# Scores of a clustered feed-forward layer: fp32 products in place of high and low parts, and an even spread of the score chunks

### What is the reference?

```python
# x: (32, 128, 2048); B = 32 batches of 128 channels, H = 2048; 64 clusters
agg_w = jnp.einsum('bk,koi->boi', att, cond_weight[..., 0])     # att from a small MLP of cond_128
agg_b = att @ bias_k
y = jnp.einsum('boi,bih->boh', agg_w, x) + agg_b[:, :, None]    # then rows of y: (4096, 2048)

dots = softmax(y @ centroids.T / 0.1, axis=-1)                  # the scores
hits = dots > 0.01
query_sel = jnp.any(hits, axis=1)
cluster_sel = jnp.any(hits, axis=0)
row_sel = cluster_sel[assignments]
dense = y @ weight.T + bias
out = x + jnp.where(query_sel[:, None] & row_sel[None, :], dense, 0)
```

### Which lines change?

The dots of a pair are copied out of PSUM whole, as fp32, where they were split in a high and a low part. The turning is then one fp32 product for each batch in place of two fp32r ones. The turned dots are copied whole too, and the mixing is one fp32 product for each batch with `agg_w` itself in place of two with its parts; the high and low parts of `agg_w` are still made, for the mixing of the dense product. On VectorE the subtractions that made the low parts go, and one addition over the scores. `agg_w` gets a ring of four buffers.

In the tables, the first 16 chunks of the scores stand 3 steps apart (steps 12 to 57; before, 12 to 47), the other 48 stand 3 or 4 apart up to the same last step 238 (before, 4 apart from step 50). The sum of X for units 8 to 31 of the first two phases is placed at most 6 steps behind the end of the unit four before it; it was 2 or 5. All steps that hang on `SCORED` move with it.

```diff
--- before.py
+++ after.py
@@ -92,7 +92,9 @@
...
 Z_LO_AT = after(2, 6)
-X_SUM_AT = {at: n + 4 for at, n in after(2, 5).items() if n >= 4}
+
+X_SUM_AT = {min(END[n] + 6, END[n + 1]): n + 4 for n in range(4, EARLY - 4)}
+X_SUM_AT.update({at: n + 4 for at, n in after(2, 5).items() if n >= EARLY - 4})
 X_SUM_AT.update({9: 2, 12: 3, 25: 4, 26: 5, 33: 6, 35: 7})
@@ -140,7 +142,7 @@
...
 
-DOTS = [12 + 38 * i // 16 if i < 16 else 4 * i - 14 for i in range(4 * UNITS)]
+DOTS = [12 + 3 * i if i < 16 else 60 + 178 * (i - 16) // 47 for i in range(4 * UNITS)]
 DOTS_AT = {at: i for i, at in enumerate(DOTS)}
@@ -296,16 +298,14 @@
...
         att_bc = sb_early("att_bc", [P, B * K], F32)
-        agg_w = sb_early("agg_w", [P, P], F32)
+        agg_w = sb_early("agg_w", [P, AGG_RING, P], F32)
         h1 = sb_early("h1", [P, B], F32)
...
         att_diag = sb_early("att_diag", [B, B * K], F32)
-        dt_hi = sb_early("dt_hi", [P, 2 * P], F32R)
-        dt_lo = sb_early("dt_lo", [P, 2 * P], F32R)
-        xc = sb_early("xc", [P, 2, 2, NC], F32R)
+        dots = sb_early("dots", [P, 2 * P], F32)
+        xc = sb_early("xc", [P, 2, NC], F32)
         stacked = sb_early("stacked", [P, NC], F32)
-        stacked_r = sb_early("stacked_r", [P, NC], F32R)
         c_sum = sb_early("c_sum", [P, NC], F32)
@@ -337,7 +337,7 @@
...
         xc_ps = e_ps[:, 1, 0:2 * NC].rearrange("p (b c) -> p b c", b=2)
-        sc_ps = e_ps[:, 1, P:3 * P].rearrange("p (b c) -> p b c", b=2)
+        sc_ps = e_ps[:, 1, P:2 * P].rearrange("p (b c) -> p b c", b=2)
         csum_ps = e_ps[:, 1, 3 * P:3 * P + NC]
...
...
@@ -792,17 +788,17 @@
...
 
-            def split_dots(pair):
+            def copy_dots(pair):
                 act.wait_ge(dx_used, 4 * pair + 4)
...
                     act.wait_ge(xc_made, pair)
-                nc.scalar.copy(dt_hi[:, :], dots_ps).then_inc(dt_hi_ready, 1)
-
-            def split_xc(pair):
+                nc.scalar.copy(dots[:, :], dots_ps).then_inc(dots_ready, 1)
+
+            def copy_xc(pair):
                 act.wait_ge(xc_made, pair + 1)
...
                     act.wait_ge(scores_made, pair)
-                nc.scalar.copy(xc[:, :, 0, :], xc_ps).then_inc(xc_hi_ready, 1)
+                nc.scalar.copy(xc[:, :, :], xc_ps).then_inc(xc_ready, 1)
 
@@ -845,9 +841,9 @@
...
                 if at in DT_AT:
-                    split_dots(DT_AT[at])
+                    copy_dots(DT_AT[at])
                 if at in XC_AT:
-                    split_xc(XC_AT[at])
+                    copy_xc(XC_AT[at])
                 if at - 2 in HITS_AT:
@@ -1006,16 +1002,6 @@
...
 
-            def split_dots(pair):
-                dve.wait_ge(dt_hi_ready, pair + 1)
-                nc.vector.tensor_tensor(dt_lo[:, :], dots_ps, dt_hi[:, :].bitcast(F32),
-                                        ALU.subtract).then_inc(dt_lo_ready, 1)
-
-            def split_xc(pair):
-                dve.wait_ge(xc_hi_ready, pair + 1)
-                nc.vector.tensor_tensor(xc[:, :, 1, :], xc_ps, xc[:, :, 0, :].bitcast(F32),
-                                        ALU.subtract).then_inc(xc_lo_ready, 1)
-
             def find_hits(pair):
@@ -1024,12 +1010,9 @@
...
                     nc.vector.scalar_tensor_tensor(out=scores[:, i, :], in0=c_rowsum[:, :], scalar=agg_b[:, b + i:b + i + 1],
-                                                   in1=sc_ps[:, i, 0:NC], op0=ALU.mult,
-                                                   op1=ALU.add).then_inc(scores_begun, 1)
-                dve.wait_ge(scores_begun, 2 * pair + 2)
-                nc.vector.tensor_tensor(scores[:, :, :], scores[:, :, :], sc_ps[:, :, NC:2 * NC],
-                                        ALU.add).then_inc(scores_ready, 1)
-                dve.wait_ge(scores_ready, pair + 1)
+                                                   in1=sc_ps[:, i, :], op0=ALU.mult,
+                                                   op1=ALU.add).then_inc(scores_ready, 1)
+                dve.wait_ge(scores_ready, 2 * pair + 2)
                 nc.vector.tensor_reduce(row_max[:, :], scores[:, :, :], AX_X, ALU.max).then_inc(row_max_ready, 1)
@@ -1060,14 +1043,15 @@
...
                     dve.wait_ge(agg_ready, b)
-                nc.vector.tensor_reduce(agg_w[:, :], terms, AX_X, ALU.add).then_inc(agg_w_ready, 1)
+                if b >= AGG_RING:
+                    dve.wait_ge(scores_made, (b - AGG_RING) // 2 + 1)
+                nc.vector.tensor_reduce(agg_w[:, slot, :], terms, AX_X, ALU.add).then_inc(agg_w_ready, 1)
                 dve.wait_ge(agg_w_ready, b + 1)
...
                     dve.wait_ge(agg_out[slot], 16 * (b // AGG_RING))
-                    dve.wait_ge(scores_made, (b - AGG_RING) // 2 + 1)
-                nc.vector.tensor_copy(agg[:, slot, 0, :], agg_w[:, :]).then_inc(agg_hi_ready, 1)
+                nc.vector.tensor_copy(agg[:, slot, 0, :], agg_w[:, slot, :]).then_inc(agg_hi_ready, 1)
                 dve.wait_ge(agg_hi_ready, b + 1)
-                nc.vector.tensor_tensor(agg[:, slot, 1, :], agg_w[:, :], agg[:, slot, 0, :].bitcast(F32),
+                nc.vector.tensor_tensor(agg[:, slot, 1, :], agg_w[:, slot, :], agg[:, slot, 0, :].bitcast(F32),
                                         ALU.subtract).then_inc(agg_ready, 1)
@@ -1121,8 +1105,6 @@
...
                                             ALU.add).then_inc(c_sum_ready, 1)
-                    dve.wait_ge(stacked_ready, 2)
-                    nc.vector.tensor_copy(stacked_r[:, :], stacked[:, :]).then_inc(stacked_r_ready, 1)
                 if at == 14:
@@ -1146,12 +1128,8 @@
...
                     split_dots_x(DX_AT[at])
-                if at in DT_AT:
-                    split_dots(DT_AT[at])
                 if at in AGG_AT:
                     make_agg(AGG_AT[at])
-                if at in XC_AT:
-                    split_xc(XC_AT[at])
                 if at in HITS_AT:
@@ -1194,14 +1172,14 @@
...
         def _(pe):
-            def dots(i):
+            def add_dots(i):
                 pair, c = divmod(i, CHUNK)
...
                     else:
-                        pe.wait_ge(dt_lo_ready, pair)
+                        pe.wait_ge(dots_ready, pair)
                 for k in range(CHUNK):
@@ -1211,29 +1189,25 @@
...
             def turn_dots(pair):
-                pe.wait_ge(dt_lo_ready, pair + 1)
+                pe.wait_ge(dots_ready, pair + 1)
                 if pair == 0:
-                    pe.wait_ge(stacked_r_ready, 1)
+                    pe.wait_ge(stacked_ready, 2)
 
...
                 else:
-                    pe.wait_ge(scores_ready, pair)
+                    pe.wait_ge(scores_ready, 2 * pair)
                 if pair == RS_PAIR + 1:
...
                 for i in range(2):
-                    for part in (dt_hi, dt_lo):
-                        last = nc.tensor.matmul(xc_ps[:, i, :], part[:, i * P:(i + 1) * P], stacked_r[:, :],
-                                                start=(part is dt_hi), stop=(part is dt_lo))
+                    last = nc.tensor.matmul(xc_ps[:, i, :], dots[:, i * P:(i + 1) * P], stacked[:, :], start=True, stop=True)
                 last.then_inc(xc_made, 1)
...
             def mix_dots(pair):
-                pe.wait_ge(xc_lo_ready, pair + 1)
+                pe.wait_ge(xc_ready, pair + 1)
                 pe.wait_ge(agg_ready, 2 * pair + 2)
...
                     slot = (2 * pair + i) % AGG_RING
-                    nc.tensor.matmul(sc_ps[:, i, :], agg[:, slot, 0, :], xc[:, i, :, :].rearrange("p a c -> p (a c)"),
-                                     start=True, stop=False)
-                    last = nc.tensor.matmul(sc_ps[:, i, 0:NC], agg[:, slot, 1, :], xc[:, i, 0, :], start=False, stop=True)
+                    last = nc.tensor.matmul(sc_ps[:, i, :], agg_w[:, slot, :], xc[:, i, :], start=True, stop=True)
                 last.then_inc(scores_made, 1)
@@ -1311,7 +1285,7 @@
...
                 if at in DOTS_AT:
-                    dots(DOTS_AT[at])
+                    add_dots(DOTS_AT[at])
                 if at in TURN_AT:
@@ -1319,11 +1293,11 @@
...
                     pe.wait_ge(ident_ready, 1)
-                    pe.wait_ge(scores_ready, RS_PAIR + 1)
+                    pe.wait_ge(scores_ready, 2 * RS_PAIR + 2)
                     nc.tensor.matmul(turned_ps, row_total[:, :], ident[:, :], start=True, stop=True).then_inc(rows_turned, 1)
...
                     pe.wait_ge(any_ready, 2)
-                    pe.wait_ge(dt_lo_ready, PAIRS)
+                    pe.wait_ge(dots_ready, PAIRS)
                     nc.tensor.matmul(e_ps[:, 0, 0:P], any_both[:, :, :].rearrange("p a n -> p (a n)"), ones[:, :],
```

More of the change, by code:

```diff
@@ L395, in adaln_ffn_kernel @@
         dx_used = sem("dx_used")
-        dt_hi_ready = sem("dt_hi_ready")
-        dt_lo_ready = sem("dt_lo_ready")
+        dots_ready = sem("dots_ready")
         xc_made = sem("xc_made")
-        xc_hi_ready = sem("xc_hi_ready")
-        xc_lo_ready = sem("xc_lo_ready")
+        xc_ready = sem("xc_ready")
```

(2 more changed lines are left out.)

### What did one profiled run look like?

One profiled execution on the slowest core, in us unless ns is written; L12 is line 12 of the kernel. 1 busy time (PEld: TensorE's weight loads), 2 busy tenths in 40 slices (PEclk: granted clock), 3 DMA queues, 4 the chain that ended last, 5 costly groups with the idle time before them and its releaser, 6 DMA issues.

```text
span 1419.7 us, 16743 instructions
## 1 busy us (share of the span) xinstructions
PE 1397.4 (98%) x6420; PEld 1159.6 (82%) x6420; DVE 1088.1 (77%) x1148; ACT 396.2 (28%) x500; POOL 87.5 (6%) x173
## 2 busy tenths in 40 slices
PE   7999999999999999999999999999999999999997
PEld 5887888888888788888888888888888888888886
DVE  6886668667766878988978987455678898897776
ACT  5444635455433112222112130111211222211110
POOL 0000000000000000000100001100000000000000
PEclk9999999999999999999999999999999999999999
DMA  8455743665537878987889998899977786777541
GB/s 300 171 197 201 267 165 145 243 235 176 205 139 253 297 280 318 350 315 286 314 290 344 362 329 298 292 339 384 357 288 273 278 309 225 271 268 268 198 145 75
DMA packets 112464, 370.92 MB, mean 261 GB/s; under 512 B 12528, under 2 KB 24960, under 8 KB 112384
## 3 DMA queue, kind: packets, MB, share of 16 engines
q1 hardware_dynamic: 89328, 285.95, 56.7%
q0 software_dynamic: 23056, 83.90, 15.5%
HBM read 281.70 MB, written 88.09 MB: 260 GB/s over the span
## 4 chain that ended last, share of the span: by engine, by line
PE 96%; DVE 2%; issue 1%; DMA 1%; SPq 0%; ACT 0%; POOL 0%; DVEq 0%; POOLq 0%; ACTq 0%
PE z_ps L1284 85%; PE e_ps L1249 6%; PE e_ps L1208 4%; DMA x_raw<-in_xT 1%; PE e_ps L1225 0%; DVE agg_w L1063 0%; DVE c_raw L1059 0%; PE e_ps L1234 0%; DVE c_buf L875 0%; PE e_ps L1236 0%; DVE dx_lo L1006 0%; SPq L546 0%; DVE temp L953 0%; SPq L568 0%; DVE temp L945 0%
## 5 line engine op out<-in xcount | busy, mean ns | idle before, releaser
L1284 PE MATMUL z_ps<-w_hi,x_hi 128*128 128x512 f32 x1792 | 559.3, 393 | 8.0 <-ACT w_hi L755 8.0
L1284 PE MATMUL z_ps<-w_lo,x_hi 128*128 128x512 f32 x1792 | 555.5, 390 | 1.8 <-DVE w_lo L905 1.8
L1284 PE MATMUL z_ps<-w_hi,x_lo 128*128 128x512 f32 x1792 | 554.3, 390 | 0.0
L1284 PEld LDWEIGHTS z_ps<-w_lo,x_hi 128*128 128x128 f32 x1792 | 336.7, 188 | 74.8 <-DVE w_lo L905 3.4
L1284 PEld LDWEIGHTS z_ps<-w_hi,x_lo 128*128 128x128 f32 x1792 | 336.9, 188 | 71.3
L1284 PEld LDWEIGHTS z_ps<-w_hi,x_hi 128*128 128x128 f32 x1792 | 330.3, 188 | 73.9 <-issue 10.1
L741 ACT CAST x_hi<-x_raw 128x1024 fp32r<-128x1024 f32 x80 | 84.2, 1052 | 618.2 <-PE z_ps L1284 592.4
L917 DVE TENSOR_TENSOR c_buf<-c_buf,z_ps 128x1024 f32<-128x1024 f32 x95 | 114.4, 1218 | 85.3 <-PE z_ps L1284 80.2
L945 DVE TENSOR_TENSOR temp<-temp,e_ps 128x1024 f32<-128x1024 f32 x63 | 76.8, 1218 | 77.2 <-PE e_ps L1249 76.9
L893 DVE TENSOR_TENSOR x_lo<-x_raw,x_hi 128x1024 fp32r<-128x1024 f32 x80 | 97.5, 1218 | 4.4 <-ACT x_hi L741 4.4
L1249 PE MATMUL e_ps<-z_hi,agg 128*128 128x512 f32 x256 | 91.4, 397 | 2.5 <-DVE z_lo L974 2.2
(11 more groups left out here) (114 smaller groups left out, 938.8 us busy)
## 6 DMA issues: line engine op xcount, KB each, us to landing
x_raw<-in_xT SPq DMA_DIRECT2D x190, 512.0 KB, 6.7
w_raw<-in_w SPq DMA_DIRECT2D x78, 512.0 KB, 6.1
c_buf<-partial_m SPq DMA_DIRECT2D x64, 512.0 KB, 5.3
fin<-in_x SPq DMA_DIRECT2D x64, 512.0 KB, 5.5
out<-fin POOLq DMA_DIRECT2D x63, 512.0 KB, 4.9
partial_m<-c_buf POOLq DMA_DIRECT2D x32, 512.0 KB, 3.0
w_raw<-in_w_rows SPq DMA_DIRECT2D x32, 512.0 KB, 4.5
partial_n<-c_buf POOLq DMA_DIRECT2D x32, 512.0 KB, 5.9
```

What stands on the lines that cost most here:

```text
L1284: last = nc.tensor.matmul(z_of(n)[:, c, :], xt[:, s, kt * P:(kt + 1) * P], wt[:, j % W_RING, c * BANK:(c + 1) * BANK], start=(kt == 0 and ...
```

### How long did it take before?

| | |
|---|---|
| time, median of 3 runs | 1424.84 us (1422.35 to 1425.18) |
| time of the profiled execution | 1421.59 us |
| its span in the trace | 1419.7 us |
| mean granted clock of TensorE | 0.997 |
| TensorE busy | 1397.4 us, 98% |
| VectorE busy | 1088.1 us, 77% |
| ScalarE busy | 396.2 us, 28% |
| chain that ended last | 96% TensorE, 2% VectorE, 1% DMA |

### Did it help?

Change in run time: -0.48%.

| | before | after |
|---|---|---|
| median time (6 runs each) | 1424.39 us (1422.35 to 1425.18) | 1417.21 us (1416.33 to 1418.48) |
| profiled execution | 1421.59 us | 1416.33 us |
| its span | 1419.7 us | 1414.5 us |
| VectorE busy | 1088.1 us | 1076.1 us |
| TensorE busy | 1397.4 us | 1396.1 us |

The kernel became faster: the ratio is 0.9952, 95% interval 0.9939 to 0.9965, so 0.48% or about 7 us. The forecast of 1419.4 us had the direction and the range right.

A forecast was written before the change was run, and what follows sets the result against it. The prediction took TensorE to bound the kernel and summed 3.9 us of waits, 1.5 us of clock and 0.6 us of products to 6.0 us, counting on 5.4. It forecast 1419.4 us, range 1416.5 to 1423.5.

The forecast's parts named there:

- TensorE sets the end: Whole kernel: TensorE is busy for 1397.4 of 1419.7 us, so its work and waits set the time.
- the 3.9 us: At the turning (L1225): all that TensorE waits for once the scores have begun, 3.9 us, for the pair before's scores.
- the even spread takes both waits away: First four pairs: ends 12 steps apart instead of 9 or 10 leave four steps between, removing 3.9 us of waiting.
- 1.5 us come back from the clock: The 32 matmuls after the wait: they took 1.5 us more as the clock fell; this should go too.
- the products save 0.6 us on TensorE: Turning and mixing, 16 pairs: fp32 products take 10.9 us where fp32r ones took 11.5 us, 0.6 us less.
- the feared 1439 us: Rival, turning and mixing: fp32 records don't overlap, 31.4 us in place of 11.5, time 1439 us; slower given 0.06.
- the later sum of X does no harm: Sums of X on VectorE: placed later, they still stand some ten steps ahead of TensorE's first use.
- The discount to 5.4 us: First 120 us: the 6.0 us sum cut to 5.4, since some VectorE work may still come late.

### Why was the prediction right, and which of its steps were not?

**The main cause.** The gain is the removal of two waits of TensorE for the scores, 3.9 us together, and of what the matmuls behind them lost, above all by the fall of the clock behind the longer wait of 3.2 us. They were made by the order of work on VectorE: at two steps of the schedule, the making of a weight matrix (`make_agg`) for the next pair of batches stood ahead of the scores for which TensorE's next turning (`turn_dots`) waited; at the longer wait this held the scores back by 2.98 us. Looking for the hits, the piece that makes the scores, one step earlier in the kernel before, one number and nothing else, gave 1416.92 us, ratio 0.9955 (0.9941 to 0.9969), and no wait for scores; the whole change gave 1417.21 us, ratio 0.9952 (0.9939 to 0.9965). The scores began only behind the last piece of the making of weights, at 110.86 us, though the product that they needed had been finished on TensorE long before, at about 104.4 us. The Trainium skill says in "Perfetto Trace Analysis", section "Tensor Engine Instruction (MATMUL, LD_WEIGHTS)", that ACT and DVE are strict FIFO. The order in this trace agrees.

**That TensorE sets the end, and that its few waits are where time can be won: right.** TensorE was busy 98% of the span and its busy time hardly moved (1397.4 to 1396.1 us). VectorE lost 12 us of work, and that alone was worth little: with the fp32 products and the old tables, the time was 1422.28 us, ratio 0.9989. One reading was too narrow: the 3.9 us are not all that TensorE waited for once the scores had begun. It also waited 0.3 and 2.2 us for z_lo, the low part that VectorE makes of a finished sum, and both waits are still there after the change.

**That the even spread takes both waits away: right in its result, too wide in its reason.** The prediction put the waits down to pairs that end 9 or 10 steps apart, with one step between a pair's scores and the next turning. The two new tables (the spread and the later sums of X) in the kernel before, with its high and low parts kept, gave 1418.04 us, ratio 0.9963 (0.9951 to 0.9976), and no wait for scores. But the pairs can stay as close as they were. At 12 steps apart the scores of the third pair have step 59 and the makings of weights 58 and 62, so the scores pass ahead of the second one; moving them from step 52 to 51 does the same without any spreading. There the first four pairs still end 9 or 10 steps apart, and TensorE waits for no scores.

**That 1.5 us come back from the clock: the mechanism held, the term was too small.** It was read from one execution, and from 32 matmuls behind the wait. With the turning and the six matmuls right after it, the same trace holds a loss of 1.8 us. Of this 0.24 us is not the clock: a turning behind a wait took 0.60 us in place of 0.36 us at a granted clock of 1.00 too, behind the short wait of 0.7 us. The forecast had no term for that, and in this trace it comes twice. A second execution of the unchanged kernel, at 1424.24 us, waited the same 3.9 us and lost 3.3 us behind the long wait (11.50 us for 42 matmuls that take 8.24 us at 2.4 GHz). Its mean granted clock from 90 to 120 us was 0.89, in the first one 0.94, and 1.00 where the wait is gone. So for this execution, which lies near the median of before, the gain in the part with the scores adds up to 3.9 + 0.24 + 3.3 = 7.4 us, and between the medians the difference was 7.2 us; for the first one, 2.8 us under its median, it adds up to 6.0 us. The forecast took its sum from the first and set it against the median. That most executions near the median lose as much as this one is inferred from one trace.

**That the products save 0.6 us on TensorE: wrong.** The estimate took 0.17 us for an fp32 product of 64 columns from the only one in the trace before, so 0.34 us for the two of a turning. They take 0.39 us, and four fp32r ones took 0.36 us. Behind either form the large matmuls lose some 0.1 us more. The records do overlap with their neighbours, so the feared 1439 us did not come: one lasts 261 ns in the mean, and four pass in 0.39 us. Compared over all sixteen pairs with no wait in either kernel, the two forms differ by 0.05 us (402.91 us with fp32 products, 402.86 us with high and low parts). So the forecast's sum of 6.0 us, 3.9 + 1.5 + 0.6, met the 6.0 us of the profiled execution in part by luck: the 0.6 us of the products are nothing, and the loss behind the waits was 0.6 us larger than its 1.5 us. The Trainium skill says in "FP8 and Floating Point Precision", section "TensorE Precision Notes", that true fp32 takes four passes through the array. The trace shows two records for each such product, not passes; two fp32 products of 64 columns took about as long as four fp32r ones.

**That the later sum of X does no harm: right; whether it does some good is not shown.** With the sums at their old steps and the rest of the change in place the kernel took 1419.05 us against 1417.21 us, with intervals of the ratios that overlap. In its trace TensorE waited 0.6 us for the copy of the dots, which stood on ScalarE behind a row sum whose data was asked for some 1.3 us later than after the change, counted from each trace's start of the scores. But TensorE waited 0.9 us at the same point, behind the same row sum, in the kernel with both new tables and high and low parts, which has the later sums too. The forecast had no term for either.

**The discount to 5.4 us was not needed.** The forecast summed 6.0 us and took off 0.6 us for VectorE work that might still come late. After the change TensorE waits for nothing between 32 and 600 us.

**What stays open.** The change's stretch from the first chunk of scores to the last large matmul is 0.4 us longer than with the hits alone moved (1373.5 and 1373.1 us). Up to the last mixing the two are equal (402.90 and 402.86 us), so it lies behind the scores; the waits there are the same 0.3 us in both, and the medians don't tell the two kernels apart. A second wait for z_lo between 800 and 950 us, of 0.3 to 1.2 us, came in four of the eight traces, one of them of the unchanged kernel; no run separates its cause.

### What carries over to other kernels?

When the bound engine waits for another one, look at what that other engine did in the last few microseconds ahead of the release: if it is a piece that nobody needs yet, placed at the same step of the schedule, swap the two before anything is spread out or made cheaper. A wait of a matmul engine near its full load can be dearer than its length: here a wait of 3.2 us, with the fall of the clock behind it, cost 1.8 to 3.3 us more, and one of 0.7 us cost 0.24 us more at the full clock. When one profiled execution lies near an end of the measured times, a sum of its waits belongs to that execution and not to the median.

### What did the runs show of the hardware that I had not expected?

The price of one and the same wait differs between executions: 3.2 us of idle TensorE were followed by a loss of 1.8 us in one and 3.3 us in the other, at the same place with the same work, with a mean granted clock of 0.83 and 0.71 over the 42 matmuls behind it. Behind the wait of 0.7 us the clock stayed at 1.00, and a turning still took 0.60 us in place of 0.36 us. The time of the unchanged kernel scattered from 1421.06 to 1427.57 us over 16 runs, and that of the kernel with only the hits moved from 1416.56 to 1417.81 us over 4.

The small products in fp32 cost as much as their fp32r parts: for a turning, four records of 64 columns took 0.39 us against 0.36 us, and over sixteen turnings and mixings the difference was 0.05 us in 402.9 us. What it saves is the work of VectorE that makes low parts.
